# Likelihood layer of a two-layer network: a later start for GpSimd's two operations, and the next tile's first tanh ahead of a sigmoid

**Trace summary.** How to read it: one execution, slowest core, us unless ns; L and a number is a source line. 1 busy time by engine, 2 the same in 40 slices (tenths; PEclk the granted TensorE clock), 3 DMA queues, 4 the chain that set the end, 5 groups by cost and what they waited for, 6 DMA issues and landing times. The chain is left out here.

```text
span 10006.3 us, 206430 instructions
## 1 busy us (share of the span) xinstructions
PE 9253.4 (92%) x69680; PEld 4277.0 (43%) x69680; DVE 8862.8 (89%) x8697; ACT 6594.3 (66%) x7136; POOL 1659.5 (17%) x1276
## 2 busy tenths in 40 slices
PE   6999989899899898998996599999999999999998
PEld 3444444444444444444442244444444444444443
DVE  6988978788789788887884799999999999999999
ACT  3545445444454454454541599999999999999998
POOL 0000000000000000000000133333333333333332
PEclk9999989999899899999998799999999999999999
DMA  3236545455465464564547344444444444444444
GB/s 106 72 85 171 161 127 166 126 167 161 127 168 159 129 174 126 160 168 117 154 134 263 81 119 119 120 120 119 120 119 121 118 120 119 121 120 119 121 119 105
DMA packets 719855, 1331.50 MB, mean 133 GB/s; under 512 B 106800, under 2 KB 457152, under 8 KB 719120
## 3 DMA queue, kind: packets, MB, share of 16 engines
q1 hardware_dynamic: 717392, 1322.55, 49.2%
q10 hardware_dynamic: 1792, 0.01, 0.0%
q0 software_dynamic: 64, 0.07, 0.0%
HBM read 817.67 MB, written 504.57 MB: 132 GB/s over the span
## 5 line engine op out<-in xcount | busy, mean ns | idle before, releaser
L1251 DVE SCALAR_TENSOR_TENSOR acc<-pbuf,dwc,acc 128x1024 f32<-128x1024 f32 x3072 | 3716.3, 1278 | 534.1 <-ACT acc L673 522.0
L824 PE MATMUL ps<-t0b,w 64*64 64x456 f32 x10656 | 2230.1, 546 | 267.4 <-ACT t0b L756 251.3
L824 PE MATMUL ps<-zb,w 64*64 64x456 f32 x10656 | 2216.3, 542 | 0.0
L824 PE MATMUL ps<-zb,w3h 64*64 64x456 f32 x10656 | 2215.5, 547 | 0.0
L824 PE MATMUL ps<-t2b,w3t 64*64 64x456 f32 x10656 | 2185.9, 542 | 0.0
L1436 DVE SCALAR_TENSOR_TENSOR zb<-t1b,cur,zb 128x1368 f32<-128x1368 f32 x888 | 1638.4, 1845 | 0.0
L1430 DVE SCALAR_TENSOR_TENSOR zb<-xr,cur,ps 128x1368 f32<-128x1368 f32 x888 | 1449.5, 1632 | 71.8 <-PE ps L824 48.7
L824 PEld LDWEIGHTS ps<-t0b,w 64*64 64x64 f32 x10656 | 818.9, 133 | 1483.2 <-issue 1481.8
L772 ACT ACTIVATE t2b<-ps,cur 128x1368 f32<-128x1368 f32 x888 | 1244.1, 1401 | 269.0 <-PE ps L824 267.1
L756 ACT ACTIVATE t0b<-xr,cur 128x1368 f32<-128x1368 f32 x888 | 1346.0, 1516 | 72.4 <-POOL w3t L564 72.4
L824 PEld LDWEIGHTS ps<-zb,w 64*64 64x64 f32 x10656 | 909.3, 133 | 999.2 <-issue 992.8
(11 more groups left out here) (171 smaller groups left out, 10285.0 us busy)
## 6 DMA issues: line engine op xcount, KB each, us to landing
xr<-x_scratch SPq DMA_DIRECT2D x740, 342.0 KB, 4.9
x_scratch<-yxa SPq DMA_DIRECT2D x112, 1536.0 KB, 5.8
x_scratch<-yxb SPq DMA_DIRECT2D x224, 384.0 KB, 7.4
sxa<-in_x_dram SPq DMA_DIRECT2D x128, 512.0 KB, 5.6
v_scratch<-acc SPq DMA_DIRECT2D x512, 128.0 KB, 2.5
yxa<-in_x_dram SPq DMA_DIRECT2D x128, 512.0 KB, 6.6
va<-v_scratch SPq DMA_DIRECT2D x128, 512.0 KB, 7.5
xd<-x_scratch SPq DMA_DIRECT2D x740, 85.5 KB
```

The source lines that it names most:

```text
L824: return nc.tensor.matmul(o, l, r, start=start, stop=stop, **kw)
L1251: nc.vector.scalar_tensor_tensor(out=a, in0=pbuf[:, s, t, dy:dy + RB, dx:dx + W], scalar=dwc[:, t, TAPS[n]:TAPS[n] + 1], in1=a, op0=ALU.mu ...
```

**Starting point.**

| | before |
|---|---|
| time, median of 3 (lowest to highest) | 10010.54 us (10007.5 to 10016.99) |
| profiled execution: time, span | 10008.11 us, 10006.3 us |
| busy: PE, DVE, ACT, POOL | 9253.4, 8862.8, 6594.3, 1659.5 us |
| mean granted TensorE clock | 0.972 |
| gated sum, DVE L1436, x888 | mean 1845 ns |
| fused evacuation, DVE L1430, x888 | mean 1632 ns |
| difference POOL L570, product POOL L573, x444 each | mean 1164 ns, 2330 ns |
| TensorE waiting for the first tanh, 5700 to 9980 us | 139.9 us in 420 waits |
| ScalarE's third tanh waiting for TensorE, same stretch | 258.7 us in 438 waits |

**Reference program.**

```python
def _logits_cumulative(logits, ms, bs, fs):
    for i in range(4):
        logits = einsum('cof,cfn->con', softplus(ms[i]), logits) + bs[i]
        if i < 3:
            logits = logits + tanh(fs[i]) * tanh(logits)
    return logits
...
lower = _logits_cumulative(xq - 0.5, ms, bs, fs)
upper = _logits_cumulative(xq + 0.5, ms, bs, fs)
sign = -sign(lower + upper)
likelihood = maximum(abs(sigmoid(sign * upper) - sigmoid(sign * lower)), 1e-6)
x = x + likelihood
```

**Patch.** GpSimd's `fin`, for tile m, additionally waits until `h1` of tile m + 3, lower side, is done (`h1_done` counts both sides, so that is the count 2m + 7), except for the last three tiles. In ScalarE's body the second sigmoid of tile n - 3 moves behind the lower first tanh of tile n + 1. No operation is added or taken away.

```diff
@@ -566,6 +566,8 @@
             def fin(gi, it):
                 m = gi * NIT + it
                 pool.wait_ge(sig_done, m * 2 + 2)
+                if not isinstance(m, int) or m + 3 < NG * NIT:
+                    pool.wait_ge(h1_done, m * 2 + 7)
                 ge(pool, lik_done, m)
                 nc.gpsimd.tensor_tensor(dif[:, :], sig[:, 0, :], sig[:, 1, :], ALU.subtract).then_inc(dif_done, 1)
                 pool.wait_ge(dif_done, m + 1)
@@ -796,13 +798,13 @@
                     t2(n - 1, 0, w1_)
                 if w is not None:
                     t1(n, 0, par, w)
-                if fin3:
-                    fin_sigmoid(n - 3, 1, 1 - par)
                 if wn is not None:
                     if it == NIT - 1:
                         act.wait_ge(mats_ready, gi + 2)
                     i = (it + 1) % NIT
                     t0(n + 1, 0, i % 3, xr_count(gi + (it + 1) // NIT, i), wn)
+                if fin3:
+                    fin_sigmoid(n - 3, 1, 1 - par)
```

**Effect.** The edit hardly moved the run time (-0.46%).

The changed kernel takes 9967.01 us (median of 6 runs, 9964.43 to 9972.5), the kernel before 10011.25 us in the same comparison: a ratio of 0.9954, 95% interval 0.9944 to 0.9965. It is faster by 44 us, a quarter of the 174 us forecast, and lies far outside the range.

A forecast was written before the change was run, and what follows sets the result against it. The prediction took two rings of dependences to bound the second layer, the longer through VectorE setting the pace afterwards: 9.77 - 0.39 = 9.38 us per tile, 444 x 0.39 = 173 us less, so 9836 us, range 9795 to 9900 us.

The forecast's parts named there:

- the ring through the first tanh and TensorE: Second layer: sigmoid, first tanh, then TensorE; moving the sigmoid out was to take 0.47 us per tile, 209 us, from it.
- The gated sum falls from 2.05 to 1.64 us: VectorE, second layer: the gated sum overlapped by GpSimd was to lose nearly all its 0.41 us excess per tile.
- the strongest way named to the other side: VectorE's comparisons and evacuations stretched by GpSimd, losing over 0.7 us per tile, about 10,140 us; chance of slower 0.03.
- the longer ring, the one through VectorE: Second layer: dependences through VectorE and its gated sums, predicted to set the pace after the change at 9.38 us per tile.
- The 0.39 us: Second layer: predicted saving per tile on the way through VectorE, from 9.77 to 9.38 us.
- the 0.41 us: VectorE, second layer: predicted cost per tile of GpSimd's overlap with one gated sum, 2.05 against 1.64 us.
- the 0.05 us that were to return: Second layer: overlap that might come back at the tail of GpSimd's product, about 0.05 us.
- 444 tiles times 0.39 us is 173 us less: Whole second layer: the saving of 0.39 us was applied to all 444 tiles, giving 173 us less.

**Why the prediction was wrong.**

**The main cause.** The change shortened the ring that set the pace, the closed chain of waits from ScalarE's first tanh through TensorE and back. A tile that nothing else disturbs now takes 9.28 us instead of 9.73, and the moved sigmoid alone does that. Two limits that had lain just behind this ring took about three quarters of the gain back, and each suffices alone. One is the time that SyncE needs to issue the transfers, the other a stall of TensorE at the head of each pass of the loop. The first was lifted by making one transfer out of each pair that covers 16 and 5 rows (46 issues per group of six tiles, not 66, with the same bytes), the second by putting ten groups into a pass of the loop in place of two:

| the changed kernel | loop of 35 passes | loop of 7 passes |
|---|---|---|
| transfers as they were | 9967.01 us | 9958.67 us |
| pairs of transfers merged | 9952.54 us | 9799.58 us |

Lifting one brings 8 or 14 us (so little that the intervals overlap), lifting both 167 us. The kernel before, with both lifted, takes 9989.21 us, so the change is then worth 190 us. There the changed kernel meets a third floor: over 300 us TensorE was busy for 299.80.

**The limit that holds the kernel as changed: SyncE's issuing of transfers.** A group of six tiles has 66 transfers, and issuing them, with SyncE's register work between them, takes 58 to 59 us, while six tiles of 9.28 us need 55.7. The input that VectorE adds last then arrives late (176.6 us of waiting that the kernel before did not have), and SyncE is 30% of the chain that ended last, from 0%. With the loop at 7 passes, merging the pairs of transfers, the same bytes in 20 issues fewer per group, took the time from 9958.67 to 9799.58 us. Merging also changes how the rows are laid into transfers, and no run separates that from the number of issues. Pressure back from the DMA queues is unlikely: with the pairs merged SyncE waited 1094.9 us for free buffers, yet the transfers left as they were took as long to issue as in the full queue (medians 0.65 us for a first load of the input, 0.73 us for a load and 0.74 us for a store of a group's last tile, in both).

**The limit behind it: TensorE at the head of each pass.** With the transfers merged, TensorE stood still there in the middle of a block of products, with no semaphore in play. The two steps at the head took 5.2 us more on average than two steps elsewhere, once in each of 35 passes. With 7 passes in place of 35, 153 us went (9952.54 to 9799.58 us); most heads that were left also lost less, 1.2 to 1.8 us, and why is open. In the trace with 35 passes and merged pairs three 16 KB packets of the instruction queue start 4.7 and 5.2 us apart around the stall (7546.9, 7552.1 and 7556.8 us, the stall's two gaps ending at 7550.33 and 7554.69), where in the 150 us around them they are 9 to 16 us apart; the records do not say for which engine. The Trainium skill, Runtime: NRT & Kernel Launch, section Instruction fetch mechanics, says that a taken branch to a page outside the two that are held has to wait until the target's instructions are fetched by DMA. The trace agrees so far: the stall lies at the loop's head, shows no wait for data, and falls among these packets. That it is the fetch itself no run isolated, and the cause of the stall stays open. In the kernel before, with the pairs merged, going from 35 to 7 passes brought only 22 us (10011.4 to 9989.21), 0.8 us per pass. That the waits for the tanh hid the rest there is argued, not shown.

Point by point:

- *The second sigmoid leaves the ring through the first tanh and TensorE, worth 0.47 us per tile.* Right in mechanism and size: steps fell from 9.73 to 9.28 us in the undisturbed tiles (0.45 us), and TensorE's waits for that tanh from 139.9 to 1.4 us.
- *The gated sum falls from 2.05 to 1.64 us, as GpSimd runs behind it.* Right: the mean fell from 1845 to 1642 ns. The later start disturbed neither the comparisons (means of 677 to 680 ns before, 683 to 686 ns after) nor the evacuation (1632 to 1633 ns), so the strongest way named to the other side, that these would be stretched and the time rise to about 10,140 us, did not come.
- *After the change the longer ring, the one through VectorE, sets the pace at 9.38 us.* Wrong in its mechanism. With GpSimd's wait alone (transfers merged) the kernel took 10001.43 us and its steps stayed at 9.78 us although the gated sum was short; with ScalarE's order alone it took 9952.0 us, as with both (9952.54 us). So the ring through the first tanh had set the pace. After it the floor is TensorE without a pause, 9.28 us, with VectorE busy for 298.38 of the same 300 us. The forecast had no sum for TensorE, so that its 9.38 us lies near this is in part luck. Moving the sigmoid also moved most of the difference out of the way of the gated sum (mean 1660 ns with the order alone and merged transfers). Where they still met, with the order alone and the transfers as they were, the gated sum took 2.5 us and the step 10.2 us: there VectorE did set the pace (busy for 49.83 of 50 us), and that is what GpSimd's wait guards against. (The 0.39 us is also not the 0.41 us less the 0.05 us that were to return; that makes 13 us and decides nothing.)
- *444 tiles times 0.39 us is 173 us less.* This is the step that failed the forecast. It let all tiles run at the pace of the inside of a group, and asked which wait ends last only among the four compute engines. The missing term is a bound for SyncE, against the forecast's 6 x 9.38 = 56.3 us per group. In the kernel before a group takes SyncE 58.8 us, of which 0.5 us are first loads of the input that took longer than their usual 0.65 us; that leaves 58.3 us, and after the change it measured 58.2. With it the sum would have been (58.8 - 58.3) x 74, an estimate of 37 us, near the 44 measured. The stall at the head of a pass, 153 us once SyncE is relieved, was the second term put at nothing.

**What to carry to other kernels.**

Before a ring of dependences is priced, each queue needs its own floor over a whole period of the loop, SyncE's issuing included: count the issues, take the mean time from one to the next, and compare the sum with the new period. A gain is capped by the distance to the next floor, here 0.5 us per group on SyncE and not the 2.7 us that the shorter steps gave. Where one limit is lifted and little comes, look for a second of the same size before the theory is dropped; two limits at one height show only when both are lifted together.

**What the runs showed of the hardware beyond that.**

A GpSimd operation with both inputs in SBUF and a gated sum of VectorE with two inputs there took turns. In the kernel before, the difference ended at 7502.30 us, and the gated sum beside it, begun at 7501.69, ended at 7503.74, 0.41 us late. The product, begun at 7502.37, ended at 7504.76, 1.2 us late and 1.02 us behind the gated sum, which it did not slow. Strict turns from record to record would give 0.61 us and the product's own 1.17 us; both came out 0.15 to 0.2 us shorter, and why is not shown. The comparisons (677 to 686 ns in both kernels) and the evacuation (1632 and 1633 ns), which read PSUM for one operand, were not slowed by the same two operations. The Trainium skill, SBUF — State Buffer, section SBUF: two separate sides, calls the shared pair of ports "an exclusive lock, not a bandwidth split"; the traces agree but for those 0.2 us, with 2.05 to 2.56 us for a gated sum of 1.64 us, and 1.83 to 2.39 us for operations of 1.17 us on GpSimd, and whichever began first was not slowed.

What an issue costs SyncE here does not follow its bytes. In the changed kernel the median issue took 0.60 to 0.65 us for 85.5 KB over 16 rows and 0.76 to 0.82 us for 26.7 KB over 5 rows; merged, 112.2 KB over 21 rows, it took 0.81 to 0.86 us. So merging a pair saved about the time of one issue.
